# Two value projections moved behind two groups of row-maximum scores

## The diff under test

Both l0 value projections are issued after both `max_scores` groups of tile 0 instead of in front of each. They write banks A0 and A1, once the first `row_max` has read these, and ScalarE copies from there. The two pairs of tile 1's first group follow in the order 1, 0, pair 0 after the values have been copied out. As the pairs no longer finish in the order of one count, each pair gets its own semaphore.

```diff
--- before.py
+++ after.py
@@ -150,7 +150,8 @@
         zeros_ready, ident_filled, ident_ready = sem("zeros_ready"), sem("ident_filled"), sem("ident_ready")
         mask_ready, max_ready, ones_ready, half_ready = (sem(n + "_ready") for n in ("mask", "max", "ones", "half"))
         keep_ready, resid0_ready, beta_b2_ready = sem("keep_ready"), sem("resid0_ready"), sem("beta_b2_ready")
-        max_full, max_done, neg_high, neg_low = sem("max_full"), sem("max_done"), sem("neg_high"), sem("neg_low")
+        max_full, max_done = (sem("max_full_0"), sem("max_full_1")), sem("max_done")
+        neg_high, neg_low = sem("neg_high"), sem("neg_low")
         bv_added = sem("bv_added")
         neg_turned, negT_out_0, negT_out_1 = sem("neg_turned"), sem("negT_out_0"), sem("negT_out_1")
 
@@ -243,7 +244,7 @@
                         at = slice(32 * j, 32 * j + 32)
                         last = mm(ps[:, base + j, e * S:(e + 1) * S], l0.q[at, half, e, tile(t)], l0.kT[at, half, :])
                         if e and j % 2:
-                            last.then_inc(max_full, 1)
+                            last.then_inc(max_full[j // 2], 1)
 
             def turn_neg(t, bank):
                 pe.wait_ge(neg_low, t + 1)
@@ -346,19 +347,20 @@
             pe.wait_ge(loaded["ck"], 16)
             for half in range(HALVES):
                 project(S2 + half, w["l0"]["k"], cT, slice(0, S), half, slice(0, S)).then_inc(l0.k_full, 1)
-            pe.wait_ge(loaded["wv_l0"], 16)
             pe.wait_ge(l0.q_out, 1)
-            project_v(S0, slice(0, D), l0, cT, 0).then_inc(l0.v_full, 1)
             pe.wait_ge(l0.k_out, 1)
             max_scores(0, 0, A0)
             pe.wait_ge(l0.q_out, 2)
-            project_v(S1, slice(0, D), l0, cT, 1).then_inc(l0.v_full, 1)
             pe.wait_ge(l0.k_out, 2)
+            max_scores(0, 1, S0)
+            pe.wait_ge(loaded["wv_l0"], 16)
+            pe.wait_ge(max_done, 1)
+            for t in range(T):
+                project_v(A0 + t, slice(0, D), l0, cT, t).then_inc(l0.v_full, 1)
+            pe.wait_ge(max_done, 2)
+            max_scores(1, 0, A0, [1])
             pe.wait_ge(l0.v_out, 2)
-            max_scores(0, 1, S0)
-            for p in range(PAIRS):
-                pe.wait_ge(max_done, 1 + p)
-                max_scores(1, 0, A0, [p])
+            max_scores(1, 0, A0, [0])
             pe.wait_ge(ident_ready, 1)
             pe.wait_ge(max_ready, 1)
             turn_neg(0, S3)
@@ -502,8 +504,8 @@
             evac_k(0)
             evac_k(1)
             act.wait_ge(ones_ready, 1)
-            evac_v_tile(l0, 0, S0)
-            evac_v_tile(l0, 1, S1)
+            evac_v_tile(l0, 0, A0)
+            evac_v_tile(l0, 1, A1)
             act.wait_ge(neg_turned, 1)
             nc.scalar.copy(negT[0][:], ps[:, S3, :]).then_inc(negT_out_0, 1)
             exps(l0, 0, 0)
@@ -569,7 +571,7 @@
                                         ).then_inc(ph.q_out, 1)
 
             def row_max(n, base, t, half, p):
-                dve.wait_ge(max_full, n + 1)
+                dve.wait_ge(max_full[p], n // 2 + 1)
                 nc.vector.tensor_reduce(rneg[:, t, half, 2 * p:2 * p + 2, :],
                                         ps[:, base + 2 * p:base + 2 * p + 2, :].rearrange("p j (e n) -> p j e n", e=EO),
                                         AX.X, ALU.max, negate=True).then_inc(max_done, 1)
```

## What the kernel has to compute

```python
V = split_heads(v @ Wv + bv)      # v = k = ctx, q = x
K = split_heads(k @ Wk + bk)
Q = split_heads(q @ Wq + bq)
scores = jnp.einsum('bhqd,bhkd->bhqk', Q, K) / jnp.sqrt(jnp.float32(d))
attn = jax.nn.softmax(scores, axis=-1)
ctx = jnp.einsum('bhqk,bhkd->bhqd', attn, V)
...
out = ctx @ Wo + bo + q
```

## Baseline

| what | value |
|---|---|
| time, median of 3 runs (lowest to highest) | 104.31 us (101.14 to 110.7) |
| the profiled execution's own time | 100.55 us |
| its span on the slowest core (core 0) | 98.8 us |
| spans of cores 0 to 7 | 98.8, 95.6, 95.2, 96.0, 97.4, 96.5, 93.5, 96.9 us |
| mean granted clock of cores 0 to 7 | 0.917, 0.982, 0.967, 0.949, 0.931, 0.951, 0.985, 0.962 |
| busy share on core 0: TensorE, VectorE, ScalarE, GpSimd | 85%, 55%, 40%, 22% |
| chain that ended last, by engine | PE 73%, DVE 9%, issue 8%, ACT 5% |

### Profiler output for the unedited kernel

One profiled execution on the slowest core, in us unless ns is written; L12 is line 12 of the kernel. 1 busy time (PEld: TensorE's weight loads), 2 busy tenths in 40 slices (PEclk: granted clock), 3 DMA queues, 4 the chain that ended last, 5 costly groups with the idle time before them and its releaser, 6 DMA issues.

```text
span 98.8 us, 2174 instructions; the slowest of 8 cores (93.5 to 98.8 us)
## 1 busy us (share of the span) xinstructions
PE 83.9 (85%) x901; PEld 63.4 (64%) x901; DVE 54.8 (55%) x132; ACT 39.7 (40%) x62; POOL 21.7 (22%) x37
## 2 busy tenths in 40 slices
PE   4999972899999788799999999399967899999800
PEld 1388661796585557687767787188544599999600
DVE  1005289907316549536567997596788926105461
ACT  6001310234455370175775421871439652562100
POOL 6700230610000250250000170540003702502020
PEclk9999999555589999999999999975999999999995
DMA  1989699999920000000000000000000000000101
GB/s 23 324 195 99 192 347 418 327 329 353 342 90 7 0 0 0 3 7 0 0 7 0 0 0 7 0 0 0 3 0 7 0 7 0 0 0 0 53 0 53
DMA packets 2745, 7.88 MB, mean 80 GB/s; under 512 B 688, under 2 KB 944, under 8 KB 2352
## 3 DMA queue, kind: packets, MB, share of 16 engines
q1 hardware_dynamic: 2736, 7.75, 26.1%
HBM read 7.48 MB, written 0.26 MB: 78 GB/s over the span
## 4 chain that ended last, share of the span: by engine, by line
PE 73%; DVE 9%; issue 8%; ACT 5%; POOL 2%; POOLq 1%; DVEq 0%
PE ps L174 70%; PE ps L177 3%; DVE rneg L573 2%; ACT probs L472 2%; ACT L537 1%; POOL rstd L790 1%; DVE acc L597 1%; POOLq L89 1%; DVE context L607 1%; POOL zeros L800 1%; DVE y L621 1%; DVE xn L777 1%; DVE out_rows L780 0%; DVE stats L629 0%; DVE stats L637 0%
## 5 line engine op out<-in xcount | busy, mean ns | idle before, releaser
L472 ACT ACTIVATE probs<-ps 128x1024 f32<-128x1024 f32 x24 | 23.3, 1022 | 20.0 <-PE ps L174 20.0
L790 POOL TENSOR_TENSOR rstd<-vare,neg_half 128x1 f32<-128x1 f32 x8 | 4.8, 603 | 57.3 <-DVE vare L645 48.4
L589 DVE TENSOR_SCALAR probs<-probs 128x1024 f32<-128x1024 f32 x16 | 11.4, 716 | 3.4 <-ACT probs L472 3.4
L573 DVE TENSOR_REDUCE rneg<-ps 128x4 f32<-128x1024 f32 x8 | 9.4, 1219 | 6.5 <-PE ps L174 6.5
L597 DVE STREAM_TRANSPOSE acc<-ps 128x256 f32<-128x256 f32 x12 | 5.3, 445 | 7.3 <-PE ps L174 7.2
L543 ACT ACTIVATE hidden<-ps,cols 128x128 f32<-128x128 f32 x16 | 5.8, 368 | 7.8 <-PE ps L174 7.1
L174 PE MATMUL ps<-ca_normT,w 128*128 128x128 f32 x64 | 8.4, 276 | 0.4 <-ACT ca_normT L496 0.4
L174 PEld LDWEIGHTS ps<-ca_normT,w 128*128 128x128 f32 x64 | 8.0, 191 | 0.9 <-issue 0.7
L174 PE MATMUL ps<-w,hidden 128*128 128x256 f32 x32 | 8.2, 380 | 0.0
L174 PE MATMUL ps<-l_q,l_kT 32*128 32x256 f32 x64 | 7.2, 534 | 0.6 <-issue 0.6
L174 PE MATMUL ps<-l_kT,l_q 32*128 32x256 f32 x64 | 5.9, 456 | 0.6 <-ACT l_v_ones L491 0.6
(11 more groups left out here) (93 smaller groups left out, 130.5 us busy)
## 6 DMA issues: line engine op xcount, KB each, us to landing
w<-in_L_xattn_w SPq DMA_DIRECT2D x2, 1024.0 KB, 15.1
rows<-in_rows SPq DMA_DIRECT2D x1, 1152.0 KB, 11.3
sa_in<-in_sa_in SPq DMA_DIRECT2D x1, 768.0 KB, 9.3
xq<-in_xq SPq DMA_DIRECT2D x1, 512.0 KB, 4.1
ck<-in_ck SPq DMA_DIRECT2D x1, 512.0 KB, 5.5
ca_kv<-in_ca_kv SPq DMA_DIRECT2D x1, 512.0 KB, 12.4
l_wv<-in_L_xattn_Wv SPq DMA_DIRECT2D x1, 256.0 KB, 5.9
first_rows<-in_first_rows SPq DMA_DIRECT2D x1, 256.0 KB, 8.9
```

What stands on the lines that cost most here:

```text
L472: nc.scalar.activation(probs[u][:, 2 * p:2 * p + 2, :], ps[:, S0 + 2 * p:S0 + 2 * p + 2, :], ACT.Exp, scale=SCALE).then_inc(ph.exp_done[p], 1)
L573: nc.vector.tensor_reduce(rneg[:, t, half, 2 * p:2 * p + 2, :], ps[:, base + 2 * p:base + 2 * p + 2, :].rearrange("p j (e n) -> p j e n", ...
L589: nc.vector.tensor_scalar(at, at, CLIP_LO, CLIP_HI, ALU.max, ALU.min).then_inc(ph.clip_done[p], 1)
L790: nc.gpsimd.tensor_tensor(rstd[:, t:t + 1], vare[:, t:t + 1], neg_half[:, t:t + 1], ALU.pow).then_inc(rstd_done, 1)
```

## Forecast, written ahead of the run

The prediction took a chain alternating between TensorE and VectorE as the bound where the change acts. From 101.1 us, the lowest time before, it took 1.2 and about 0.9 to reach 99.0, naming 99.3 for upward scatter, range 96.8 to 103.0.

## Measured

Run time went down by 4.3%.

| what | before | after |
|---|---|---|
| time, median (lowest to highest) | 102.72 us (100.53 to 110.7), 4 runs | 96.58 us (96.18 to 97.22), 4 runs |
| ratio after to before | | 0.9565, 95% interval 0.9444 to 0.9686 |
| profiled execution: time; span of its slowest core | 100.55 us; 98.8 us (core 0) | 96.93 us; 95.2 us (core 2) |
| spans of the cores | 93.5 to 98.8 us | 93.1 to 95.2 us |

By these runs the change takes off 4.4 us, 100.8 to 96.4 us in the mean; the two medians are further apart.

What follows compares the result with a forecast made beforehand.

Steps and rivals of the forecast that it cites:

- the chain gains 0.85 + 0.39 = 1.2 us on every core: Up to the turn: first score group starts earlier, VectorE begins 0.85 us sooner, its four reductions lose a 0.39 us wait.
- the projections, the copies and the two score pairs of tile 1 are done before the turn of the negated maxima: Moved work before the turn: projections from 12.2 to 14.3, all done at about 15.6, ahead of the turn at about 16.35.
- the idle stretch before the turn shrinks from 2.07 to about 0.8 us: TensorE before the turn: projections fill its idle time, leaving about 0.8 us, so most cores were expected to keep the clock.
- the clock takes another 1 to 2 us off the slowest core: Behind the turn: most cores keep full clock instead of 0.50, saving 1 to 2 us on the slowest; later falls remain.
- The weighting: In the sum, the clock's gain of 1 to 2 us was entered, weighted, as about 0.9 us.
- the way to the other side: Before the turn: a late second copy delays tile 1's pairs, more cores lose clock, 103.5 us; slower by over 2%: 0.08.

## Review

### Why the prediction was right on the way and too small in size

The kernel went from 102.72 to 96.58 us in the medians (ratio 0.9565, interval 0.9444 to 0.9686; 100.8 to 96.4 us in the means). The main cause of the measured outcome is that TensorE keeps its clock: the value projections fill an idle stretch of 2.07 us, behind which five of eight cores had fallen to half the clock, and the core that set the end had lost 3.3 us by it. The shorter chain comes second, with 1.36 us on every core. In repeated executions the two lie closer together than in this profile: five dummy matmuls in the idle stretch of the old order, which hold the clock and leave the chain as it was, took the mean from 100.3 to 98.6 us.

- Forecast: the chain gains 0.85 + 0.39 = 1.2 us on every core, and most of it reaches the end. Right, a little small. At the same clock the stretch from the first key copy to the first `bn_stats` (the start of the layer norm behind l0) fell from 20.4 to 19.04 us: 1.36 us, of which 0.86 us (2.73 to 1.87 behind the copy) is the earlier first reduction and the rest the closed gap between the reductions (two and two from 11.82 to 16.93 us before, 5.11 us, now all four in 4.62). The rest of the slowest core's span, 66 us, stayed as it was, so all of it arrived.
- Forecast: the projections, the copies and the two score pairs of tile 1 are done before the turn of the negated maxima. Right: the pairs end 0.34 us before it.
- Forecast: the idle stretch before the turn shrinks from 2.07 to about 0.8 us, and most cores keep the clock. Right, and further than forecast: 0.34 us of idle time, and all eight cores kept it, where five of eight had lost it in the execution before.
- Forecast: the clock takes another 1 to 2 us off the slowest core, which entered the sum as 0.9. This step failed, in the size of its term. Core 0 before took 23.73 us for a stretch that cores with the full clock took 20.4 us for, 3.3 us, and it set the end at 98.8 us against 95.6 us of core 1, whose clock stayed; the two spans were at hand. In the first runs the 4.4 us between the means, less the 1.36 us of the chain, leave 3.0 us for it. Measured directly, the term was 1.7 us in the old order (the dummy matmuls, 100.3 to 98.6 us) and 3.5 us in the new (with the value projections left out 100.0 us in place of 96.5). So 1 to 2 us was fair for the old order and low for the profiled execution and the new order. The weighting that made 0.9 of it was below every one of these, and no reason was given for it.
- Forecast: 101.1 us less these terms is 99.0, and 99.3 is named. With 1.36 for the chain and 3.3 for the clock the sum would have been 96.4 us; measured 96.58, which lies 0.2 us below the low end of the range given, 96.8. With the 1.7 us of the dummy matmuls it would have been 98.0 us. That the first comes so close is partly luck, since the kernel before alone ranged from 99.09 to 101.59 us in later executions, with between none and six cores fallen as judged by their mean clocks.
- Forecast of the way to the other side: a late copy only moves the hole, 103.5 us. It did not happen: the second value copy started at 15.31 us and took 0.37 us on the slowest core, and the pair that waits for it was done before the turn at 17.20.

The shorter chain alone would not have done it. With the projections left out, so that the chain was the new one and TensorE idle, the kernel took 100.0 us, against 100.3 us of the kernel before.

The Trainium skill ("TensorE: Matmul & The Clock Gate", the section on what is actually happening) says that a gate sets TensorE's rate at 1.2 or 2.4 GHz by how busy the engine has been of late. The traces agree: the granted clock showed the levels 0.50 and 1.00, and it stayed at 1.00 where TensorE was given work, real or of zeros. The length of one idle stretch does not decide alone: the same 2.07 us left three of eight cores at 1.00.

### What to carry to other kernels

When a stretch of TensorE behind an idle time runs at half the clock, look for work that is needed only later and can be issued in that idle time: it is then not only free, it also keeps the clock. Price such a move in two parts, the chain at equal clock (from the cores that kept it) and the clock (slowest core against those). The first is steady (1.36 us here). The second is a draw that differs between executions (3.3 us in the profile before, 1.7 us in the mean of repeated runs), so take it from several executions and give it a range in place of a discount. A quick test of the second part is a handful of dummy matmuls in the hole. And do not shorten a chain in front of an idle stretch without filling the stretch: here that alone gained 0.3 us.

### What the runs showed of the hardware

- The same idle stretch of 2.07 us made some cores of one execution fall and left others: five fell, for about 3 to 10 us, and three did not. Two shorter ones, 1.67 and 1.60 us with 1.16 us of matmuls between them (the changed kernel without its value projections), made all eight fall in the profiled execution; by the mean clocks 3 to 5 fell in the three others.
- The levels can be read in single rows: the turn of four 128x128 transposes took 0.63 us at 1.00 and 1.09 us at 0.50; 16 records of the score matmuls took 1.15 us at 1.00 and 2.09 us at 0.50.
- Leaving 2 us of TensorE work out made a kernel 3.5 us slower in the mean, since the work had been holding the clock.
- The second fall, between 60 and 70 us, looks alike: in the kernel before, cores 0 and 5 both stood idle for 1.6 us ahead of a transpose (at 63.57 and 62.71 us); core 0 then fell to 0.50 for about 3 us and took 66.0 us from the first `bn_stats` of l0 to the end, core 5 kept 1.00 and took 64.5. These 1.4 us are still in the changed kernel.
- Open: which cores fall and for how long was not controlled in any run; why the same idle stretch strikes some cores and not others is not shown, and no run filled the idle time ahead of the second fall.
